# A graph layer with linear attention on one core: key maximum kept while the rows are made, attention in pieces, each output made twice from PSUM

## The diff under test

- In `node_rows`, VectorE keeps a running maximum of the keys, one 128x128 operation a tile; the one large reduction in `linear_attention` goes.
- Maximum, shift, exponential and sum of the queries, and the shift of the keys, are done in pieces of 7 tiles, in another order.
- `b_out` is added to the mixer (in the 32 rows of one head, whose queries sum to 1), and a second mixer has `g_out` multiplied in. ScalarE takes the squares from PSUM, and the output isn't copied out. When the norms are known, TensorE makes every output again with the second mixer, and one VectorE operation makes the base row from PSUM.
- VectorE prepares the residual rows (`again`, `add_bias`) and the tables for the edge stage (`far_visits`) within the first loop; ScalarE did the former before. The loops over the tiles are unrolled.
- In `edge_pass`, the clearing of `arena` moves from behind the first batch to the head of the stage.

```diff
@@ node_rows, VectorE
+            def most_keys(it, g):
+                t = it * R + g
+                dve.wait_ge(ps_q_free, t + 3)
+                dve.wait_ge(most_steps, t + 1)
+                nc.vector.tensor_tensor(k.k_max[:, :].unsqueeze(1), k.k_max[:, :].unsqueeze(1), k.qkv[:, bass.ds(t, 1), MHID:2 * MHID],
+                                        ALU.max).then_inc(most_steps, 1)
+
             with dve.Fori(0, NT // R) as it:
                 for g in range(R):
                     destination_rows(it, g)
+                    most_keys(it, g)
...
@@ edge_pass, VectorE
+            nc.vector.memset(k.arena[:, 0:NT * ROW], 0.0).then_inc(added, 2)
             for s in range(3):
...
             batch(0, 0, 0, True, False, False, False)
-            nc.vector.memset(k.arena[:, 0:NT * ROW], 0.0).then_inc(added, 2)
...
@@ linear_attention, VectorE
-            link(nc.vector.tensor_reduce(q_max[:, :], q_heads, AX.X, ALU.max))
-            nc.vector.tensor_tensor(q_heads, q_heads, q_max[:, :].rearrange("p (t h) -> p t h", h=MH).unsqueeze(3)
-                                    .to_broadcast([P, NT, MH, MD]), ALU.subtract).then_inc(q_shifted, 1)
+            def most_q(first, last):
+                link(nc.vector.tensor_reduce(q_max[:, first * G * MH:last * G * MH], q_heads[:, first * G:last * G], AX.X, ALU.max))
+
+            def shift_q(c):
+                nc.vector.tensor_tensor(q_heads[:, tiles(c)], q_heads[:, tiles(c)],
+                                        q_max[:, c * G * MH:(c + 1) * G * MH].rearrange("p (t h) -> p t h", h=MH).unsqueeze(3)
+                                        .to_broadcast([P, G, MH, MD]), ALU.subtract).then_inc(q_shifted, 1)
+
+            def total_q(c):
+                part = q_sum[:, c * G * MH:(c + 1) * G * MH]
+                dve.wait_ge(q_exp, c + 1)
+                link(nc.vector.tensor_reduce(part, q_heads[:, tiles(c)], AX.X, ALU.add))
+                link(nc.vector.reciprocal(part, part))
...
-            nc.vector.tensor_reduce(k_max[:, :], keys.rearrange("p t c -> p c t"), AX.X, ALU.max).then_inc(kmax_ready, 1)
-            dve.wait_ge(small_in, 96)
+            nc.vector.tensor_tensor(k_max[:, :], k_max[:, :], keys[:, NT - 1, :], ALU.max).then_inc(kmax_ready, 1)
+            most_q(0, 3)
+            dve.wait_ge(small_in, 80)
...
             nc.vector.tensor_scalar(k_top[:, 3:4], k_top[:, 2:3], -1.0, None, ALU.mult).then_inc(top_ready, 1)
+            most_q(3, 5)
             dve.wait_ge(top_spread, 1)
             link(nc.vector.tensor_copy(k_top_row[:, :], ps_b[:, 0:P]))
-            nc.vector.tensor_tensor(keys, keys, k_top_row[:, :].unsqueeze(1).to_broadcast([P, NT, P]), ALU.subtract).then_inc(k_shifted, 1)
-            dve.wait_ge(q_exp, 1)
-            link(nc.vector.tensor_reduce(q_sum[:, :], q_heads, AX.X, ALU.add))
-            link(nc.vector.reciprocal(q_sum[:, :], q_sum[:, :]))
+            for c in range(NT // G):
+                nc.vector.tensor_tensor(keys[:, tiles(c)], keys[:, tiles(c)], k_top_row[:, :].unsqueeze(1).to_broadcast([P, G, P]),
+                                        ALU.subtract).then_inc(k_shifted, 1)
+            most_q(5, 7)
...
+            for c in range(NT // G):
+                shift_q(c)
             dve.wait_ge(context_done, 1)
...
+            total_q(0)
             dve.wait_ge(ctx_turned, 1)
             nc.vector.tensor_copy(context_t[:, :], ps_b[:, P:2 * P]).then_inc(ctx_t_ready, 1)
+            total_q(1)
             dve.wait_ge(mixed, 1)
-            nc.vector.tensor_copy(mixer[:, :], ps_a[:, 0:C]).then_inc(mixer_ready, 1)
+            dve.wait_ge(b_in, 16)
+            link(nc.vector.tensor_tensor(mixer[:, :], ps_a[:, 0:C], b_out[:, :], ALU.add))
+            nc.vector.tensor_tensor(mixer_g[:, :], mixer[:, :], g_out[:, :], ALU.mult).then_inc(mixer_ready, 1)
...
+            def add_bias(c):
+                part = k.x_res[:, c * G:(c + 1) * G, :]
+                dve.wait_ge(xn_ready, (c + 1) * G)
+                nc.vector.tensor_tensor(part, part, bias[:, :].unsqueeze(1).to_broadcast([P, G, C]), ALU.add).then_inc(biased, 1)
...
+            def again(t):
+                nc.vector.tensor_scalar(k.x_res[:, t, :], k.x_res[:, t, :], rstd_1[:, t:t + 1], k.shift[:, t:t + 1],
+                                        ALU.mult, ALU.add).then_inc(xn_ready, 1)
+
+            for t in range(NT):
+                normed_q(t)
+                again(t)
+                if t % G == G - 1:
+                    add_bias(t // G)
+                if t % G == 3 and t // G + 2 < NT // G:
+                    total_q(t // G + 2)
+                if t in (10, 17):
+                    far_visits(0 if t == 10 else 1)
...
+            dve.wait_ge(roots, 1)
...
+            dve.wait_ge(biased, NT // G)
+            for t in range(NT):
+                g = t % G
+                dve.wait_ge(again_done, t + 1)
+                if t >= G:
+                    dve.wait_ge(base_out[g], 16 * (t // G))
+                nc.vector.scalar_tensor_tensor(base[:, g, :], ps_g[t % 4][:, 0:C], out_norm[:, t:t + 1], k.x_res[:, t, :],
+                                               ALU.mult, ALU.add).then_inc(base_ready, 1)
...
@@ linear_attention, ScalarE
+            def squares_of(t):
+                act.wait_ge(out_done, t + 1)
                 act.wait_ge(squared, t + 1)
+                nc.scalar.activation(squares[:, t % 2, :], ps_o[t % 2][:, 0:C], ACT.Square, accum_out=out_norm[:, t:t + 1]).then_inc(squared, 1)
...
@@ linear_attention, TensorE
+            def output_again(t):
+                if t >= 4:
+                    pe.wait_ge(base_ready, t - 3)
+                nc.tensor.matmul(ps_g[t % 4][:, 0:C], k.qkv[:, t, 0:P], mixer_g[:, :], start=True, stop=True).then_inc(again_done, 1)
+
+            turn_q(0)
+            for t in range(NT):
+                if t + 1 < NT:
+                    turn_q(t + 1)
+                output(t)
+            pe.wait_ge(squared, NT + 2)
+            for t in range(NT):
+                output_again(t)
```

More of the change, by code:

```diff
@@ L430, in node_rows @@
         ones_set, stat_steps, squared, rooted = sem("ones_set"), sem("stat_steps"), sem("squared"), sem("rooted")
+        most_steps = sem("most_steps")
         block = ctx.enter_context(nc.Block())
@@ L485, in _ @@
             link = chain(dve, dve_step)
+            nc.vector.memset(k.k_max[:, :], -BIG).then_inc(most_steps, 1)
             dve.wait_ge(w_in, 80)
@@ L1070, in linear_attention @@
         beyond = sb("beyond", [P, 1])
-        k_max = sb("k_max", [P, MHID])
+        k_max = k.k_max
         k_top = sb("k_top", [P, 4])
@@ L1087, in linear_attention @@
         mixer = sb("mixer", [P, C])
+        mixer_g = sb("mixer_g", [P, C])
         k_total = sb("k_total", [P, 1])
         q_norm = sb("q_norm", [P, 4, P])
-        q_t = sb("q_t", [P, 2, P])
         squares = sb("squares_dump", [P, 2, C])
         out_norm = sb("out_norm", [P, NT])
-        xn = sb("xn_again", [P, G, C])
         rstd_1 = sb("rstd_1", [P, NT])
@@ L1100, in linear_attention @@
         ps_o = [ps(f"ps_o{i}", [P, 512]) for i in range(2)]
+        ps_g = [ps_o[0], ps_o[1], ps_qt[0], ps_qt[1]]
         small_in, masks_ready, q_shifted, q_exp = sem("small_in"), sem("masks_ready"), sem("q_shifted"), sem("q_exp")
@@ L1107, in linear_attention @@
             sem("ctx_ready"), sem("ctx_turned"), sem("ctx_t_ready"), sem("mixed"), sem("mixer_ready"))
[L1108 to L1111, removed]
+        qn_ready, qn_turned, qt_ready, out_done, squared = (
+            sem("qn_ready"), sem("qn_turned"), sem("qt_ready"), sem("m_out_done"), sem("m_squared"))
+        roots, xn_ready, biased, base_ready = (
+            sem("roots"), sem("m_xn_ready"), sem("x_biased"), sem("base_ready"))
+        again_done, b_cleared, b_in = sem("again_done"), sem("b_out_cleared"), sem("b_out_in")
         iota_q = sb("iota_q", [P, P], I32)
@@ L1123, in linear_attention @@
         keys = k.qkv[:, :, MHID:2 * MHID]
-        out_raw = k.qkv[:, :, 0:C]
         @block.sync
@@ L1139, in _ @@
                     sp.dma_start(mine[H * v:H * (v + 1), :, :], own.to_broadcast([H, NBATCH, 2])).then_inc(keys_in, 16)
+            sp.wait_ge(b_cleared, 1)
+            sp.dma_start(b_out[0:MD, :], k.b_out.rearrange("(a c) -> a c", a=1).to_broadcast([MD, C])).then_inc(b_in, 16)
             sp.wait_ge(zeroed, 1)
@@ L1144, in _ @@
                 for g in range(G):
-                    sp.wait_ge(base_ready, it * G + (g + 1 + G))
+                    sp.wait_ge(base_ready, it * G + (g + 1))
                     sp.dma_start(k.base_rows[bass.ds((it * G + g) * P, P), :], base[:, g, :]).then_inc(base_out[g], 16)
             for g in range(G):
-                sp.wait_ge(base_out[g], 16 * (NT // G + 1))
+                sp.wait_ge(base_out[g], 16 * (NT // G))
             sp.wait_ge(cleared, 32)
@@ L1153, in _ @@
             link = chain(pool, pool_step)
+            nc.gpsimd.memset(b_out[:, :], 0.0).then_inc(b_cleared, 1)
```

(115 more changed lines are left out.)

1 line of the change is left out of this document (removed).

## What the kernel has to compute

```python
def _L0_mix_ref(x, t, w_qkv, mem_kv, w_out, b_out, g_out, g_pre):
    xn = rmsnorm(x, g_pre)                  # x / max(norm, 1e-12) * g * sqrt(256)
    q, k, v = split(xn @ w_qkv)             # 4 heads of 32
    k = concatenate([mem_k, k]); v = concatenate([mem_v, v])
    q = softmax(q, over the 32 of a head) * 32 ** -0.5
    k = softmax(k, over all nodes)
    context = einsum('bhdn,bhen->bhde', k, v)
    out = einsum('bhde,bhdn->bhen', context, q)
    return rmsnorm(out @ w_out + b_out, g_out) + x
x = x + gnn(layernorm(x)) + mix(layernorm(x))
```

## Baseline

| | before |
|---|---|
| median of 3 executions | 2746.93 us (2743.55 to 2747.2) |
| the profiled execution, its own time | 2740.97 us |
| its span in the profile | 2739.2 us |
| busy: PE, PEld, DVE, ACT, POOL | 76%, 61%, 68%, 45%, 46% |
| last operation of `node_rows` on DVE begins | 248.51 us |
| first operation of `linear_attention` on DVE begins | 254.64 us |
| the loop over the outputs ends, DVE goes on at | 364.89 us |
| first base row begins on DVE | 376.29 us |

### Profiler output for the unedited kernel

One profiled execution on the slowest core, in us unless ns is written; L12 is line 12 of the kernel. 1 busy time (PEld: TensorE's weight loads), 2 busy tenths in 40 slices (PEclk: granted clock), 3 DMA queues, 4 the chain that ended last, 5 costly groups with the idle time before them and its releaser, 6 DMA issues. The chain is left out here.

```text
span 2739.2 us, 55812 instructions
## 1 busy us (share of the span) xinstructions
PE 2079.5 (76%) x12607; PEld 1667.3 (61%) x12608; DVE 1872.4 (68%) x4050; ACT 1237.1 (45%) x3175; POOL 1256.4 (46%) x1409
## 2 busy tenths in 40 slices
PE   0296621677777877877787786677999999999994
PEld 0164411455555555555555554567889989898983
DVE  4577675999989998999899998835333333333331
ACT  0165442455555555555455555443333333333331
POOL 3022003777767766776677772014333333333331
PEclk9998865899999999999999999558999999999997
DMA  6234015777767776777677772545222222222224
GB/s 168 93 140 125 0 46 176 211 215 214 212 193 210 217 211 183 216 213 209 188 212 213 214 215 78 185 138 181 34 35 36 35 34 35 35 35 35 35 35 111
DMA packets 236040, 367.82 MB, mean 134 GB/s; under 512 B 48143, under 2 KB 183931, under 8 KB 235577
## 3 DMA queue, kind: packets, MB, share of 16 engines
q1 hardware_dynamic: 166173, 199.28, 23.8%
q0 software_dynamic: 63296, 159.73, 23.7%
q10 hardware_dynamic: 6348, 6.40, 0.7%
HBM read 316.14 MB, written 61.97 MB: 138 GB/s over the span
## 5 line engine op out<-in xcount | busy, mean ns | idle before, releaser
L736 POOL DMA_INDIRECT rows<-h_rows,row_idx x880 | 843.9, 959 | 368.6 <-issue 250.1
L865 PE MATMUL ps_sum<-weighted,onehot_f 128*128 128x264 f32 x1760 | 460.8, 406 | 197.4 <-DVE arena L960 168.4
L761 ACT ACTIVATE enc<-ps_enc 128x512 f32<-128x512 f32 x440 | 262.7, 597 | 538.1 <-PE ps_enc L840 520.0
L865 PEld LDWEIGHTS ps_sum<-weighted,onehot_f 128*128 128x128 f32 x1760 | 306.6, 193 | 297.1 <-ACT onehot_f L780 158.7
L853 PE MATMUL ps_hd<-hd,onehot 128*128 128x264 bf16 x2640 | 378.6, 280 | 48.3 <-issue 19.8
L1842 PE MATMUL e_ps_ht<-e_rows_t,w_now 128*128 128x128 f32 x3360 | 400.3, 278 | 0.0
L1842 PEld LDWEIGHTS e_ps_ht<-e_rows_t,w_now 128*128 128x128 f32 x3360 | 385.2, 193 | 6.1 <-issue 0.2
L1852 PE MATMUL e_ps_y<-arena,hidden_t 128*128 x1680 | 379.9, 379 | 0.0
L1804 POOL DMA_INDIRECT node_out<-e_out,node_row x105 | 181.0, 1723 | 422.9 <-ACT e_out L1886 351.9
L1852 PEld LDWEIGHTS e_ps_y<-arena,hidden_t 128*128 128x128 f32 x1680 | 311.0, 190 | 39.2
L937 DVE TENSOR_TENSOR prod<-enc,ps_hd 128x528 f32<-128x528 f32 x440 | 305.7, 696 | 27.1 <-PE ps_hd L853 25.3
(11 more groups left out here) (352 smaller groups left out, 2723.4 us busy)
## 6 DMA issues: line engine op xcount, KB each, us to landing
hd<-hd_part_rows SPq DMA_DIRECT2D x440, 198.0 KB
loc_row<-local_rows SPq DMA_DIRECT2D x110, 256.0 KB
w_raw<-in_W SPq DMA_DIRECT2D x16, 1024.0 KB, 12.2
rows<-h_rows,row_idx POOLq DMA_INDIRECT x880
hd_part_rows<-h_parts SPq DMA_DIRECT2D x49, 198.0 KB, 2.0
h_rows<-h_row SPq DMA_DIRECT2D x49, 136.0 KB, 1.7
base_rows<-base_ring SPq DMA_DIRECT2D x49, 128.0 KB, 1.7
g_base<-base_rows SPq DMA_DIRECT2D x7, 896.0 KB
```

The lines of the kernel that those rows point to most:

```text
L736: pool.indirect_dma_start(rows[s][:, v, :], None, k.h_rows[:, :], bass.IndirectOffsetOnAxis(ap=src_idx[s][:, v:v + 1], axis=0)).then_inc(r ...
L761: nc.scalar.activation(enc[:, p % 2].rearrange("p v (h d) -> p v h d", d=HW)[:, :, :, 0:D], ps_enc[:, :, :].rearrange("p v (h d) -> p v h ...
L865: last = nc.tensor.matmul(ps_sum[p % 2][:, 0:ROW], onehot_f[:, b, :], weighted[:, b, :], start=v == 0, stop=v == 1)
```

## A guess before measuring

The prediction took the stages as serial and VectorE as bounding most of the attention stage; 22 - 2 - 2 + 9 + 37 + 7 = 71 us off 2746.9 us gave 2676 us, range 2657 to 2694.

## On the chip

The kernel now needs 3.1% less time.

The changed kernel takes 2662.51 us (median of 4, 2661.55 to 2664.33) against 2747.06 us before: a ratio of 0.9694, 95% interval 0.9677 to 0.9711, 84.5 us less. The profiled executions differ by 2739.2 - 2661.4 = 77.8 us in their spans; the one before was 6 us faster than its median.

| stage | before | after | difference | forecast |
|---|---|---|---|---|
| start to the end of the node rows (VectorE) | 248.9 | 249.5 | +0.6 | +2 |
| head of the attention, to the first normalized query | 61.7 | 37.3 | -24.4 | -22 |
| first loop, to the first base row | 65.7 | 58.0 | -7.7 | -7 |
| base rows | 65.7 | 28.5 | -37.2 | -37 |
| last base row to the first gather of edge rows | 6.0 | 8.0 | +2.0 | 0 |

A forecast was written before the change was run, and what follows sets the result against it.

The forecast's parts named there:

- Head of the attention: Before the first key exponential: most of the query maximum, key shift and key maximum leave VectorE's series; gain 22 us.
- Node rows: Running maximum gives VectorE about 0.3 us more a tile, against 0.37 us a tile of waiting; loss 2 us.
- First loop and the step behind it: Loop: copy goes, residual work and tables fill VectorE to about 55 us, loss 2 us; between the loops, gain 9 us.
- Base rows: One operation waits for two partly overlapping matmul passes, about 0.57 us a tile, 28 us instead of 65; gain 37 us.
- Clearing of the arena: Edge stage: the clearing, 10.8 us, moves into the wait for the first edge rows; gain 7 us.
- The way to end slower that the forecast named: VectorE-paced node rows, half-clock unoverlapped second outputs, code stalls at 98 unrolled steps; near 2755 us, chance of slower 0.02.

## Looking back

### Why the prediction came out right, and where its steps failed

The main cause of the 84.5 us is VectorE work that stood alone on the chain between barriers: part of it is gone, the rest lies where VectorE waited. From the head of the attention to the first gather of edge rows VectorE's work fell from 142.1 to 106.1 us and its waiting from 56.9 to 25.7 us. The largest stage is the base rows, 65.7 us before and 28.5 us after; with three operations a row put back, the kernel took 2682.3 us instead of 2662.5 us. Four parts of the change were put back one at a time, and the profiled spans grew by 21.8 us (three operations a base row), 15.2 us (each output copied out of PSUM and made once), 13.3 us (the key maximum by one reduction) and 12.3 us (the clearing behind the first batch), where the whole change is worth 77.8 us; the four need not add up. The pieces of seven tiles, the tables in the loop and the unrolling were not undone by themselves, and their shares stay open.

The forecast of 2676 us, range 2657 to 2694, held; it was 13.5 us too slow. Half of that is the difference between the medians, 84.5 us apart, and the profiled executions, 77.8 us apart, and the other half lies in the stages below.

- Head of the attention, forecast -22 us: -24.4 us in the traces. The forecast had VectorE alone set the time from the maxima to the first exponential of the keys, and that held: with the key maximum taken by one reduction again the head took 11.7 us more.
- Node rows, forecast +2 us for the running maximum: +0.6 us. 0.29 us a tile fits into 0.37 us of waiting; without it the stage was no shorter (119.6 against 119.2 us).
- First loop and the step behind it, forecast -7 us: -7.7 us. The forecast said that the residual work fills VectorE to 55 us, and it did: 54.3 us busy of 58.0. That hit has luck in it. The forecast's own terms, with 0.28 us a tile for the normalized queries, add up to about 60 us, as the durations of the groups do in the trace; the busy time is less because successive operations overlap (one of 0.28 us is followed after 0.20 us), which the forecast doesn't mention. With this work behind the loop VectorE was through with the loop in 36.9 us. So the loop did not get its new work for nothing: it became faster without it, 54 us before and 37 now, and gave that back to the residual work. The copy out of PSUM is a large part of that, since with the copies back (and the residual work left in) the loop took 18 us more; how much the order of the steps and the unrolling have in it, no run separates.
- Base rows, forecast -37 us: -37.2 us. The size was right by luck and the reason wrong. The forecast took 0.57 us a row from two matmul passes that overlap in part. With the second matmuls taken away the rows still took 28.6 us, and with every second store issued on ScalarE's queue and the matmuls unchanged they took 20.8 us, 0.42 us a row. One queue issued 49 stores in 30.3 us, 0.62 us each, and only the first of them waited for its row; that is the pace, and it happens to lie near the 0.57 us. The Trainium skill, "Perfetto Trace Analysis", section DMA Optimizations, advises to balance DMAs over the engines that can issue them where the issuing engine looks busy with slices; this trace agrees, 28.5 us against 20.8 us.
- What the single operation is worth: not the 37 us of its stage. Undone together with the residual work in the loop it cost 20 us by the medians; in the trace 39.7 us more in the base rows, 15 us less in the loop and 2 us less behind them.
- Clearing of the arena, forecast -7 us: this is the term that was mis-sized. It gave -11.5 us in the trace and 15 us by the medians when it was put back. The forecast put it into the wait for the first edge rows and allowed 7 of its 10.8 us, without saying what the rest would meet. VectorE waits twice there, 8.9 us for a load and then 11.6 us for TensorE's first products, so all of the 10.84 us is hidden: the first product starts at 399.3 us with the clearing ahead of it and at 399.7 us without.
- The step to the edge stage, not in the forecast: +2.0 us, since the last stores were issued up to 2.5 us behind the last base row.
- The way to end slower that the forecast named, half the clock and stalls on unrolled code, did not occur: the granted clock was 1.00 of 2.4 GHz in the base rows, and with stores on two queues a row with its two matmul passes took 0.42 us. (The forecast put that way at 2755 us; its 14 us for the node rows and 98 steps of 0.7 us, added to 2676 us, make 2759 us.)

### What to carry to other kernels

When an operation is moved into the waits of a loop, count the loop's new pace for the engine that gets it: the move is worth the waits, not the operation. When a stage becomes several times shorter, look at what it issues: a store of 128 rows that costs 0.62 us on its queue is hidden at 1.3 us a row and sets the pace once a row could be made in 0.42 us. A matmul repeated on an engine that waits can be cheaper than a copy on the engine that everybody waits for.

### What the runs showed of the hardware

- One queue issued a store of 128 rows of 1 KB each 0.62 us (30.32 us for 49), and over two queues 49 base rows were made and stored at 291 GB/s in 20.8 us. The Trainium skill, "DMA: Bandwidth & Descriptors", section Issuing engines are not separate DMA queues, says that issuing from several engines saves only the issuing sequencer's time, usually small beside the DMA; the runs fit the first part, and here that time set the pace of the stage.
- A float32 scaling with two per-partition operands (L1272, 128x256, SBUF to SBUF) took 407 ns, nearly as long as the 424 ns that adding two tensors of that shape took in the kernel before. With one such operand that shape took 351 ns (L342), and a plain copy 286 ns (L525), so a per-partition operand costs about 60 ns, an estimate from these three groups (groups of the changed kernel, below). The rate is another matter: with one operand, 128 columns more cost 65 ns (L495 against L342), while for operations on two tensors they cost 139 ns (285 ns for 128x128, 424 ns for 128x256). The Trainium skill, "VectorE: DVE Perf Modes", section on the perf-mode tier table, gives float32 `tensor_scalar` in SBUF twice the rate of `tensor_tensor`; this trace agrees, 65 against 139 ns for 128 columns, and shows that the time for the operands stands beside it.

```profile
L342 DVE TENSOR_SCALAR key<-local,nt_base 128x256 f32<-128x256 f32 x4 | 1.4, 351 | 0.1
L495 DVE TENSOR_SCALAR w_qkv<-w_qkv,g_pre 128x384 f32<-128x384 f32 x2 | 0.8, 416 | 0.0
```
```profile
L525 DVE COPY h_dst<-h_out 128x256 f32<-128x256 f32 x45 | 12.9, 286 | 0.0
```
